# Token rows moved in two pieces, with three neighbouring tokens on each partition

**Profiler page.** One profiled execution on the slowest core, in us unless ns is written; L12 is line 12 of the kernel. 1 busy time (PEld: TensorE's weight loads), 2 busy tenths in 40 slices (PEclk: granted clock), 3 DMA queues, 4 the chain that ended last, 5 costly groups with the idle time before them and its releaser, 6 DMA issues. The chain is left out here.

```text
span 2362.7 us, 34935 instructions
## 1 busy us (share of the span) xinstructions
PE 1993.5 (84%) x12070; PEld 1789.7 (76%) x12070; DVE 1254.7 (53%) x2829; ACT 977.5 (41%) x1865; POOL 392.0 (17%) x458
## 2 busy tenths in 40 slices
PE   3555399738996999999999999649599999977998
PEld 3444299626775989889899898638499999977997
DVE  4555255468872654554555645424466666633433
ACT  4554266414442543343433334212366666642111
POOL 0025533122200000110100101110212112111520
PEclk9777699968998999999999999869799999988999
DMA  4443366454533320321303311141677677646640
GB/s 148 152 123 83 93 196 183 144 156 156 189 131 137 123 106 34 82 57 65 75 28 88 80 36 47 44 137 44 206 237 246 225 242 242 229 152 194 195 152 33
DMA packets 147536, 312.28 MB, mean 132 GB/s; under 512 B 36960, under 2 KB 45696, under 8 KB 147402
## 3 DMA queue, kind: packets, MB, share of 16 engines
q1 hardware_dynamic: 101202, 218.50, 27.8%
q0 software_dynamic: 35040, 59.24, 9.7%
q10 hardware_dynamic: 11160, 32.76, 4.5%
HBM read 210.63 MB, written 99.62 MB: 131 GB/s over the span
## 5 line engine op out<-in xcount | busy, mean ns | idle before, releaser
L77 PE MATMUL ex_gu<-ex_x_hi,ex_w_hi 128*128 128x256 f32 x744 | 210.8, 283 | 3.8 <-issue 3.8
L79 PE MATMUL ex_gu<-ex_x_hi,ex_w_lo 128*128 128x256 f32 x744 | 210.8, 283 | 0.0
L1805 ACT ACTIVATE q_ex<-q_qp,q_minus 128x376 f32<-128x376 f32 x128 | 73.4, 573 | 332.0 <-PE q_qp L79 332.0
L78 PE MATMUL ex_gu<-ex_x_lo,ex_w_hi 128*128 128x256 f32 x744 | 210.1, 282 | 0.0
L1878 DVE SCALAR_TENSOR_TENSOR q_sq<-q_qp,q_more,q_ex 128x376 f32<-128x376 f32 x128 | 77.8, 608 | 242.9 <-ACT q_ex L1808 242.7
L77 PE MATMUL q_qp<-q_x_hi,q_wq_hi 128*128 128x376 f32 x512 | 172.1, 336 | 16.7 <-DMA q_kv_lo<-kv_lo 16.2
L78 PE MATMUL q_qp<-q_x_lo,q_wq_hi 128*128 128x376 f32 x512 | 171.9, 336 | 0.0
L79 PE MATMUL q_qp<-q_x_hi,q_wq_lo 128*128 128x376 f32 x512 | 171.8, 336 | 0.0
L77 PE MATMUL q_wp<-q_wo_hi,q_a_hi 128*125 128x512 f32 x384 | 162.4, 423 | 0.0
L78 PE MATMUL q_wp<-q_wo_lo,q_a_hi 128*125 128x512 f32 x384 | 152.1, 396 | 0.0
L79 PE MATMUL q_wp<-q_wo_hi,q_a_lo 128*125 128x512 f32 x384 | 151.8, 395 | 0.0
(11 more groups left out here) (419 smaller groups left out, 5905.6 us busy)
## 6 DMA issues: line engine op xcount, KB each, us to landing
ex_w_raw<-ffn_w SPq DMA_DIRECT2D x31, 1408.0 KB
ex_w_raw<-ffn_w SPq DMA_DIRECT2D x31, 512.0 KB
y<-ex_y ACTq DMA_DIRECT2D x31, 512.0 KB
tok_y<-te_y SPq DMA_DIRECT2D x27, 512.0 KB
tr_raw<-tok_w ACTq DMA_DIRECT2D x18, 448.0 KB, 8.7
xT_hi<-kv_x_hi SPq DMA_DIRECT2D x8, 752.0 KB
xT_lo<-kv_x_lo SPq DMA_DIRECT2D x8, 752.0 KB
q_x_hi<-xT_hi SPq DMA_DIRECT2D x8, 752.0 KB
```

Of the source, the lines that this page charges most:

```text
L77: eng.matmul(out, w_hi, x_hi, start=first, stop=False)
L78: eng.matmul(out, w_hi, x_lo, start=False, stop=False)
L79: return eng.matmul(out, w_lo, x_hi, start=False, stop=last)
L1805: a.activation(ex[:, z, :], qp[:, z, 0:BN], ACT.Relu, bias=minus[:, h:h + 1], scale=-1.0).then_inc(neg_done, 1)
```

**Timings so far.**

| what | before |
|---|---|
| median of 3 runs | 2380.23 us (2376.81 to 2383.98) |
| the profiled execution's own time | 2364.36 us |
| its span | 2362.7 us |
| mean granted TensorE clock | 0.923 |
| busy: TensorE (PE) | 1993.5 us, 84% |
| busy: VectorE (DVE) | 1254.7 us, 53% |
| busy: ScalarE (ACT) | 977.5 us, 41% |
| busy: GpSimd (POOL) | 392.0 us, 17% |
| DMA | 147536 packets, 312.28 MB, 132 GB/s |

**Reference program.**

```python
def tok(x):                                   # x: 8 x 750 x 320 -> 3000 tokens of 640
    nx = ln(x.reshape(-1, 640), ln_pre_g, ln_pre_b)
    shared = swiglu(nx, shared_w12, shared_w3)
    probs = softmax(nx @ router_w.T + router_b)
    w, idx = top_k(probs, 2); w = w / (sum(w) + 1e-20)
    routed = sum over the 2 chosen of 8 experts of w * swiglu(nx, experts_w12[e], experts_w3[e])
    return ln(shared + routed, ln_post_g, ln_post_b)          # 3000 x 512

def attn(x):                                  # 16 heads of 128, 4 KV heads
    q, k, v = x @ Wq.T + bq, x @ Wk.T + bk, x @ Wv.T + bv
    sq, sk = elu(q) + 1, elu(k) + 1
    kv = einsum('bhsd,bhse->bhde', sk, v)     # per sequence and head
    return (sq @ kv) / (sq . sum(sk) + 1e-6) @ Wo.T

def ffn(x):                                   # 8 experts of 352, top 2, and a shared part of 704
    combine = normalised top-2 weights of softmax(x @ gate_w.T)
    out = sum over experts of combine * ((silu(x @ w_gate) * (x @ w_up)) @ w_down)
    return out + sigmoid(x @ shgate_w) * ((silu(x @ shw_gate) * (x @ shw_up)) @ shw_down)

h = tok(x)
h = h + attn(layernorm(h))
h = h + ffn(layernorm(h))
```

**Modification.** All transfers of token rows between memory and the 125 partitions go through a new function, which issues one transfer for partitions 0 to 111 and one for partitions 112 to 124; each adds 16 to the semaphore, so the waits count 32. The mapping of tokens becomes 375b + 3p + t in all stages, so that a partition's three rows are one run in memory, and the tables of token numbers follow it. In the routing stage, sequences 4 and 5 become two groups, and the orders of TensorE, ScalarE and VectorE change. In the join stage ScalarE issues the key and value weights only after the gathers of the first three tiles have landed. The same replacements of transfers and counts that are not shown stand in the join, attention and shared stages.

```diff
+CUT = 112
...
+
+
+def move(eng, to, src, landed):
+
+    eng.dma_start(to[0:CUT], src[0:CUT]).then_inc(landed, 16)
+    eng.dma_start(to[CUT:TP], src[CUT:TP]).then_inc(landed, 16)
...
-    GROUPS = ((0, 1), (2, 3), (4, 5), (6, ), (7, ))
+    GROUPS = ((0, 1), (2, 3), (4, ), (5, ), (6, ), (7, ))
...
-            return d[b * BT * TP:(b + 1) * BT * TP, :].rearrange("(t p) d -> p t d", p=TP)
+            return d[b * BT * TP:(b + 1) * BT * TP, :].rearrange("(p t) d -> p t d", p=TP)
...
             def load(u):
                 if u >= XR:
                     sp.wait_ge(tr_full, (u - XR + 1) * KT1)
-                    sp.wait_ge(xn_out[u % XR], 16 * (u // XR))
-                sp.dma_start(xns[u % XR][:], rows(x_src, u)).then_inc(x_in[u % XR], 16)
+                    sp.wait_ge(xn_out[u % XR], 32 * (u // XR))
+                move(sp, xns[u % XR], rows(x_src, u), x_in[u % XR])
 
             def keep(u):
                 sp.wait_ge(xn_done, (u + 1) * BT)
-                sp.dma_start(rows(xn_d, u), xns[u % XR][:]).then_inc(xn_out[u % XR], 16)
+                move(sp, rows(xn_d, u), xns[u % XR], xn_out[u % XR])
 
             for t in range(BT):
-                sp.dma_start(xns[0][:, t, :], x_src[t * TP:(t + 1) * TP, :]).then_inc(first_in[t], 16)
+                move(sp, xns[0][:, t, :], rows(x_src, 0)[:, t, :], first_in[t])
...
-            nc.gpsimd.iota(idw[:, :, :, 0], pattern=[[0, 2], [TP, NT]], base=0,
-                           channel_multiplier=1).then_inc(tables, 1)
+            for r in range(2):
+                nc.gpsimd.iota(idw[:, r, :, 0].rearrange("p (b t) -> p b t", t=BT), pattern=[[BT * TP, B], [1, BT]], base=0,
+                               channel_multiplier=BT).then_inc(tables, 1)
...
             for b in range(B - 1):
                 transposes(b + 1, 0)
                 transposes(b + 1, 1)
+                for q in ended(b - 2):
+                    ranks(q)
+                if b == 0:
+                    pe.wait_ge(wlo_done, through(1))
+                shared_half(b, 0)
                 if b:
                     token_logits(b - 1)
-                else:
-                    pe.wait_ge(wlo_done, through(1))
-                shared_half(b, 0)
                 transposes(b + 1, 2)
                 if b:
                     down(b - 1)
                 transposes(b + 1, 3)
-                for q in ended(b - 2):
-                    ranks(q)
                 shared_half(b, 1)
                 transposes(b + 1, 4)
                 router_logits(b)
             b = B - 1
+            ranks(GROUP_OF[b - 2])
             token_logits(b - 1)
             shared_half(b, 0)
             router_logits(b)
             down(b - 1)
-            ranks(GROUP_OF[b - 2])
+            ranks(GROUP_OF[b - 1])
             token_logits(b)
             shared_half(b, 1)
-            ranks(GROUP_OF[b - 1])
...
                 act.wait_ge(acc_done, (b + 1) * BT)
-                act.dma_start(rows(shared_d, b), acc[:]).then_inc(acc_out, 16)
+                move(act, rows(shared_d, b), acc, acc_out)
...
                 hidden(b)
+                copy_logits(b)
                 split_w(2 * b + 3)
-                copy_logits(b)
...
                 ahead = b + 2 < B
                 split_x(b + 1, 0)
                 if ahead:
                     statistics(b + 2, 0)
                 for q in ended(b - 2):
-                    choose(q, 1)
-                    count(q)
-                    weights(q)
+                    find_slots(q)
                 split_x(b + 1, 1)
                 if ahead:
                     statistics(b + 2, 1)
-                for q in ended(b - 1):
-                    softmax(q)
                 split_x(b + 1, 2)
                 if ahead:
                     statistics(b + 2, 2)
                     variance(b + 2)
+                for q in ended(b - 1):
+                    softmax(q)
                 split_x(b + 1, 3)
                 if ahead:
                     normalise(b + 2)
-                for q in ended(b - 2):
-                    find_slots(q)
                 split_w(2 * b + 2)
                 hidden(b)
+                for q in ended(b - 1):
+                    choose(q, 0)
                 split_x(b + 1, 4)
                 split_h(b)
                 for q in ended(b - 1):
-                    choose(q, 0)
+                    choose(q, 1)
+                    count(q)
+                    weights(q)
                 split_w(2 * b + 3)
             b = B - 1
-            two, one, nil = GROUP_OF[b - 2], GROUP_OF[b - 1], GROUP_OF[b]
-            choose(two, 1)
-            count(two)
-            weights(two)
+            one, nil = GROUP_OF[b - 1], GROUP_OF[b]
+            find_slots(GROUP_OF[b - 2])
             softmax(one)
-            find_slots(two)
             choose(one, 0)
             choose(one, 1)
             count(one)
+            weights(one)
+            find_slots(one)
             split_w(2 * b + 2)
+            softmax(nil)
             hidden(b)
-            weights(one)
-            softmax(nil)
-            find_slots(one)
             split_h(b)
             choose(nil, 0)
             choose(nil, 1)
...
         def _(act):
             a = nc.scalar
+            act.dma_start(bias[:, 0, :], bk.partition_broadcast(2)).then_inc(bias_in, 16)
+            act.dma_start(bias[:, 1, :], bv.partition_broadcast(2)).then_inc(bias_in, 16)
+            for i in range(BT):
+                act.wait_ge(y_in[i], 32)
             act.dma_start(w_raw[:, 0], wk.rearrange("(k p) n -> p k n", p=P)).then_inc(w_in, 16)
             act.dma_start(w_raw[:, 1], wv.rearrange("(k p) n -> p k n", p=P)).then_inc(w_in, 16)
-            act.dma_start(bias[:, 0, :], bk.partition_broadcast(2)).then_inc(bias_in, 16)
-            act.dma_start(bias[:, 1, :], bv.partition_broadcast(2)).then_inc(bias_in, 16)
...
-            nc.gpsimd.iota(tids[:], pattern=[[TP, NT]], base=0, channel_multiplier=1).then_inc(tables, 1)
+            nc.gpsimd.iota(tids[:].rearrange("p (b t) -> p b t", t=BT), pattern=[[BT * TP, B], [1, BT]], base=0,
+                           channel_multiplier=BT).then_inc(tables, 1)
...
                     for t in range(BT):
                         sp.wait_ge(acc_done, m * BT + t + 1)
-                        i = u * BT + t
-                        sp.dma_start(to[i * TP:(i + 1) * TP, :], base[:, o, t, :]).then_inc(stored, 16)
+                        move(sp, rows(to, u)[:, t, :], base[:, o, t, :], stored)
                 else:
                     sp.wait_ge(y2_done, (o + 1) * BT)
-                    sp.dma_start(rows(to, u), base[:, o]).then_inc(stored, 16)
+                    move(sp, rows(to, u), base[:, o], stored)
```

More of the change, by code:

```diff
@@ L293, in _ @@
             for z in range(XR):
-                sp.wait_ge(xn_out[z], 16 * ((B + XR - 1 - z) // XR))
+                sp.wait_ge(xn_out[z], 32 * ((B + XR - 1 - z) // XR))
         @block.gpsimd
@@ L316, in _ @@
                            allow_small_or_imprecise_dtypes=True).then_inc(tables, 1)
-            pool.wait_ge(tables, 11)
+            pool.wait_ge(tables, 12)
             pool.dma_start(ids_d.rearrange("(p a) o -> p (a o)", p=P // 2), zero_i).then_inc(ids_zero, 16)
@@ L401, in _ @@
             pe.wait_ge(const_in, 32)
-            pe.wait_ge(tables, 11)
+            pe.wait_ge(tables, 12)
             pe.wait_ge(rlo_done, 1)
@@ L490, in keep @@
                 if b:
-                    act.wait_ge(acc_out, 16 * b)
+                    act.wait_ge(acc_out, 32 * b)
                 else:
@@ L542, in _ @@
             keep(b)
-            act.wait_ge(acc_out, 16 * B)
+            act.wait_ge(acc_out, 32 * B)
         @block.vector
@@ L554, in statistics @@
                 if u == 0:
-                    dve.wait_ge(first_in[t], 16)
+                    dve.wait_ge(first_in[t], 32)
                 elif t == 0:
-                    dve.wait_ge(x_in[u % XR], 16 * (u // XR + (1 if u % XR else 0)))
+                    dve.wait_ge(x_in[u % XR], 32 * (u // XR + (1 if u % XR else 0)))
                 for i in range(NB):
@@ L667, in _ @@
             split_w(1)
-            dve.wait_ge(tables, 11)
+            dve.wait_ge(tables, 12)
             for b in range(B - 1):
@@ L847, in _ @@
             for u, z in enumerate(held_h):
-                sp.dma_start(z[:], shared_d[u * BT * TP:(u + 1) * BT * TP, :].rearrange("(t p) d -> p t d", p=TP))\
-                    .then_inc(base_in[u], 16)
+                move(sp, z, shared_d[u * BT * TP:(u + 1) * BT * TP, :].rearrange("(p t) d -> p t d", p=TP), base_in[u])
             for i in range(NS):
@@ L1103, in rows @@
         def rows(d, b):
-            return d[b * (BT * TP):(b + 1) * (BT * TP), :].rearrange("(t p) d -> p t d", p=TP)
+            return d[b * (BT * TP):(b + 1) * (BT * TP), :].rearrange("(p t) d -> p t d", p=TP)
         block = ctx.enter_context(nc.Block())
@@ L1111, in load_base @@
                 if u >= HR:
```

(38 more changed lines are left out.)

**After the run.** The kernel now needs 3.6% less time.

| what | before | after |
|---|---|---|
| median | 2382.11 us (2376.81 to 2390.67, 4 runs) | 2296.36 us (2294.51 to 2299.29, 4 runs) |
| the profiled execution's own time | 2364.36 us | 2299.29 us |
| its span | 2362.7 us | 2297.7 us |

The changed kernel is 86 us faster: ratio 0.9638, 95% interval 0.9607 to 0.9669. The profiled execution of the kernel before was itself 18 us under its median, so that the two traces differ by only 65 us of span; the rest of the 86 us can't be placed by them. In the later runs of the experiments the kernel before took 2369.93 or 2370.68 us (2358.44 to 2374.28 in single executions), a range that holds these 2364.36 us; why it took some 12 us more beside the changed kernel is open. So each kernel is compared with the kernel before as it ran beside it, by the ratio.

A forecast was written before the change was run, and what follows sets the result against it. The prediction took TensorE's full stretches as fixed, with only about 369 us of its idle time touchable, mostly in routing, the join's head and where stages meet. Terms 15 + 5 + 8 + 3 + 7 = 38 us gave 2342 us, range 2312 to 2374.

The forecast's parts named there:

- What bounds the kernel: Whole kernel: TensorE busy 1993.5 of 2362.7 us, its full stretches give nothing back; only about 369 us idle can be touched.
- the routing stage's term: Routing stage: copy moved ahead of the weight split, DMA engines shared more evenly; 15 of 53.9 us wait for logits saved.
- ending the ids earlier: Routing stage: ending its issue of ids earlier shortens the 41.0 us wait for the first expert gather; estimated 5 us.
- The join's head: Start of the join: holding the weights back and evening the base transfers should save about 8 us.
- The last store: Kernel's last 8 us: a 250 KB store with engines only 0.21 busy; two pieces should save about 3 us.
- Other starts of stages: First loads and the other starts of stages: perhaps 7 us together.
- The way to a slower kernel: Routing and join: rank matmuls hold TensorE for VectorE's choice, held weights arrive late; about 2395 us; chance of slower 0.08.

**Why the prediction was wrong.**

The main cause of the gain is the number of DMA engines that carry one transfer. In the kernel before, each transfer of 125 partitions ran on about five of the sixteen: the last store, alone on the DMA engines, kept a share of 0.33 busy at 127 GB/s. In pieces of 112 and 13 it reached 0.86 and 270 GB/s. Other transfers, spread over all engines, stood behind these rows on the five: that held up the weight loads of the routing stage, and through them TensorE. With this division alone, and nothing else of the change, the kernel took 2292.8 us where the kernel before took 2369.9 us; the whole change took 2296.4 us where the kernel before took 2382.1 us. With everything of the change but the cut at 115, which is 5 x 23, it took 2348.3 us; with the cut at 100, 2306.5 us.

The prediction was 2342 us, range 2312 to 2374 us, a gain of 38 us. Its direction was right, and its size was under half of the 86 us measured. Point by point:

- **What bounds the kernel.** It said that TensorE's full stretches give nothing back, and that the gain lies in the routing stage, at the join's head and at the starts of stages. This held: the token experts, the attention and the feed-forward experts kept their lengths within 1 us, and 39.6 of the 65 us between the two traces came ahead of the first token expert.
- **The step that failed: the size and the cause of the routing stage's term.** Of TensorE's 53.9 us wait for the copied logits it took 15 us as saved, by the moved copy and the pieces together, since ScalarE still had its other work; ending the ids earlier was given 5 us. The pieces were only said to share the DMA engines more evenly and had no size of their own. Measured were 39.6 us up to the first expert transpose, 4.0 of them before the first transpose of all (21.0 us before, 17.0 after), which belong to its 7 us for the first loads and other starts. The wait for the logits named the copy, but the copy stood behind a split that waited for weights, and the weights were late because of the token rows. With the pieces alone and the copy left where it was, the wait for the logits fell to 13.4 us, ScalarE's 45.9 us wait for weights vanished from the list of waits, and the first expert transpose came 42.5 us earlier. That ScalarE's other work would keep most of the wait in place was wrong.
- **How the rows held up the weights.** A weight load has 128 rows. In the kernel before, in 12 of 16 loads, 88 of its packets started together and the other 40 later, up to 11.6 us behind; 128 rows over 16 engines are 8 each, so these are the shares of 11 engines and of 5. With the pieces alone no load broke there. The waits for weights follow the cut as well: 53.3, 20.0 and 12.7 us at 115, 100 and 112. The traces name no single engine, so the five are read from the counts.
- **The orders.** With the groups and orders of the routing stage alone the kernel took 2353.0 us instead of 2369.9 us, 17 us less. Together with the pieces they brought no difference that could be measured: ratio 0.9667 (0.9646 to 0.9689) with both and 0.9671 (0.9655 to 0.9687) with the pieces alone. By an estimate from these two intervals at most some 7 us of the 17 can be left; in the traces of these two the routing stage was 9.7 us shorter with both, and the whole kernel 6.9 us. Both changes removed what late weights cost, so that their gains don't add up.
- **The join's head.** It gave 8 us; the stretch from the last expert matmul to the first transpose of the join lost 3.1 us. With the pieces alone and the weights issued at once it was 48.4 us, so that by single traces the pieces account for 2.7 of the 3.1 us, and all the rest of the change, the held weights among it, for 0.4 us. The DMA engines are 0.96 busy there after the change (0.87 before); that this left little to gain is argued and not shown. The weights that are now held back until the gathers of the first three tiles land are then waited for: the waits of the changed kernel put 8.2 us of ScalarE on `kv_w_raw`.
- **The last store.** It gave 3 us, and 4.0 us were measured. It took the last 8 us for one store of 250 KB; they carry most of three (640 KB at 80 GB/s). It read the share of 0.21 of the last 8 us as idle engines, which was right, but it did not ask how many engines the transfer kept busy at its best. In windows of 1 us the answer was a steady 0.33. All direct loads and stores of token rows in the kernel before have the same 125 partitions, so this one row bore on all of them.
- **Other starts of stages.** It gave 7 us, the first loads included. The first shared stage gave 5.3 us and the last stage 11.5 us: there one weight load holds 29.86 us of the chain that ended last before and 18.59 us after, beside the loads of the base rows. With the pieces alone these stretches were 6.4 and 11.7 us shorter than before.
- **The way to a slower kernel** (rank matmuls holding TensorE, the join's weights late) exists in the trace, as 21.6 us of waits for the running counts and the 8.2 us above, but the stretches in which they stand got shorter, not longer.

The long weight load of the last chain shows what the pieces did far from the routing stage. Kernel before, a piece of that chain in the last stage (start us, us):

```profile
2117.06 29.86 DMA fb_raw<-ffn_sh
```

and in the changed kernel:

```profile
2068.42 18.59 DMA fb_raw<-ffn_sh
```

The rest of the change gave no further time that could be measured. Rows as one run, alone, took 2373.7 us against 2369.9 us. What the mapping does beside the pieces was not measured by itself, and the traces hint at a cost: the whole change reached the first expert transpose at 234.2 us with 12.7 us of waits for weights, pieces and orders without the mapping at 221.6 us with 1.0 us. The mapping, the held weights and the orders together lie within the uncertainty of the two ratios, 0.9638 (0.9607 to 0.9669) for the whole change and 0.9671 (0.9655 to 0.9687) for the pieces alone.

**What to carry to other kernels.**

When a transfer has a number of partitions that is no multiple of 16, look at the DMA share in a window where it runs alone: a steady share of about n/16 means that n engines carry it, and try to cut it so that the large piece is a multiple of 16; here that was worth 77 us, and reordering around it 17 us that did not add. The waits may stand elsewhere: here they stood on weights of 128 partitions and on a copy behind them. When one wait hides behind another, follow it back to the transfer that is late, and do not add up cures for one cause.

**What the runs showed of the hardware.**

- Fewer, longer packets saved no time. A packet of 2048 bytes took 84 ns (median), one of 6144 bytes 234 ns where 125 partitions went as one transfer or as 115 and 10, 242 ns as 100 and 25, and 309 ns in the changed kernel. The packets of 2048 bytes kept their 84 ns in all of them, and what makes the longer ones slower is not shown. Packets by size, counts and medians from the traces:

```
                 2048 B            6144 B
before           46746, 84 ns      none
pieces alone     46746, 84 ns      none
mapping alone    24246, 84 ns      7500, 234 ns
cut at 115       24246, 84 ns      7500, 234 ns
cut at 100       24246, 84 ns      7500, 242 ns
whole change     24246, 84 ns      7500, 309 ns
```
